# The last layer takes raw rows, and mean and scale are put in behind its products

**Profiler page.** One profiled execution on the slowest core, in us unless ns is written; L12 is line 12 of the kernel. 1 busy time (PEld: TensorE's weight loads), 2 busy tenths in 40 slices (PEclk: granted clock), 3 DMA queues, 4 the chain that ended last, 5 costly groups with the idle time before them and its releaser, 6 DMA issues.

```text
span 271.2 us, 5491 instructions; the slowest of 8 cores (265.6 to 271.2 us)
## 1 busy us (share of the span) xinstructions
PE 249.3 (92%) x1973; PEld 187.8 (69%) x1973; DVE 202.6 (75%) x517; ACT 134.7 (50%) x281; POOL 141.0 (52%) x139
## 2 busy tenths in 40 slices
PE   5799993599999999999999999999999999998975
PEld 5586882587868776877688768876887688643553
DVE  0749977866996699669966996698669866995542
ACT  2446747236663667356745674456445744431200
POOL 5348510976287537753784468446844684340000
PEclk9779997599999999999999999999999999999997
DMA  6999999874989487949799989597956260060000
GB/s 151 294 341 299 306 339 322 266 222 146 308 256 364 126 307 239 357 140 306 237 327 300 282 295 345 182 265 259 350 177 232 48 263 4 0 228 7 0 2 19
DMA packets 15788, 60.44 MB, mean 223 GB/s; under 512 B 2417, under 2 KB 2802, under 8 KB 13458
## 3 DMA queue, kind: packets, MB, share of 16 engines
q1 hardware_dynamic: 15088, 59.26, 67.1%
q10 hardware_dynamic: 674, 0.83, 1.1%
HBM read 59.92 MB, written 0.16 MB: 222 GB/s over the span
## 4 chain that ended last, share of the span: by engine, by line
PE 64%; DVE 18%; issue 6%; DMA 5%; ACT 3%; POOL 2%; ACTq 0%; POOLq 0%; DVEq 0%
PE ps_o L915 10%; PE ps_p L734 10%; PE ps_p L735 9%; PE ps_p L736 9%; DVE cacc L1086 8%; PE ps_t L835 5%; PE ps_s L853 4%; DMA rows<-acs_rows 3%; PE ps_d L865 3%; DVE hid L1110 2%; PE ps_p L774 2%; DMA xt<-in_x_win 2%; DVE y_sum L1151 2%; DVE hcf L1119 2%; ACT cacc L571 2%
## 5 line engine op out<-in xcount | busy, mean ns | idle before, releaser
L1086 DVE SCALAR_TENSOR_TENSOR cacc<-ps_p,small,cacc 128x255 f32<-128x255 f32 (+2 forms) x240 | 92.2, 451 | 38.4 <-ACT cacc L571 38.2
L451 POOL TENSOR_TENSOR w_lo<-hid_raw,w_hi 128x512 fp32r<-128x512 f32 x64 | 81.2, 1290 | 72.3 <-ACT w_hi L541 72.3
L734 PE MATMUL ps_p<-h_hi,w_hi 128*128 128x256 f32 x288 | 86.4, 300 | 3.4 <-POOL w_lo L451 3.3
L735 PE MATMUL ps_p<-h_hi,w_lo 128*128 128x256 f32 x288 | 82.6, 287 | 0.0
L736 PE MATMUL ps_p<-h_lo,w_hi 128*128 128x256 f32 x288 | 82.4, 286 | 0.0
L734 PEld LDWEIGHTS ps_p<-h_hi,w_hi 128*128 128x128 f32 x288 | 56.3, 196 | 5.4 <-issue 3.6
L735 PEld LDWEIGHTS ps_p<-h_hi,w_lo 128*128 128x128 f32 x288 | 56.4, 196 | 0.1
L736 PEld LDWEIGHTS ps_p<-h_lo,w_hi 128*128 128x128 f32 x288 | 56.2, 195 | 0.0
L571 ACT ACTIVATE cacc<-ps_p,small 128x256 f32<-128x256 f32 x80 | 39.2, 540 | 34.0 <-PE ps_p L736 33.5
L579 ACT ACTIVATE ps_p<-cacc 128x512 f32<-128x512 f32 (+1 forms) x40 | 22.8, 570 | 61.4 <-DVE cacc L1086 61.3
L541 ACT ACTIVATE w_hi<-hid_raw 128x512 fp32r<-128x512 f32 x64 | 36.6, 624 | 0.0
(11 more groups left out here) (186 smaller groups left out, 287.5 us busy)
## 6 DMA issues: line engine op xcount, KB each, us to landing
hid_raw<-in_w_hid SPq DMA_DIRECT2D x16, 1024.0 KB, 9.2
gate_raw<-in_w_gate SPq DMA_DIRECT2D x32, 512.0 KB, 6.2
wo_raw<-in_w_out SPq DMA_DIRECT2D x32, 512.0 KB, 6.3
bc_raw<-in_w_bc SPq DMA_DIRECT2D x8, 512.0 KB, 8.8
rows<-acs_rows SPq DMA_DIRECT2D x14, 128.0 KB, 8.0
ctx_raw<-in_ctx SPq DMA_DIRECT2D x1, 1024.0 KB, 10.4
wup<-in_w_up SPq DMA_DIRECT2D x1, 1024.0 KB, 10.4
xt<-in_x_win ACTq DMA_DIRECT2D x1, 256.0 KB, 5.5
```

Of the source, the lines that this page charges most:

```text
L451: nc.gpsimd.tensor_tensor(w_lo[:, n % WRING, :], raw_of(n)[0], w_hi[:, n % WRING, :].bitcast(F32), ALU.subtract).then_inc(w_lo_made, 1)
L734: nc.tensor.matmul(dst, hi, h_hi[:, k, :], start=first, stop=False)
L735: nc.tensor.matmul(dst, lo, h_hi[:, k, :], start=False, stop=False)
L1086: nc.vector.scalar_tensor_tensor(out=dst, in0=seen, scalar=conv_all[:, g, c, TAPS - 1 - j:TAPS - j], in1=dst, op0=ALU.mult, op1=ALU.add).t ...
```

**Starting point.**

- median of 3 runs: 272.31 us (271.43 to 273.42)
- profiled execution: 272.97 us
- its span, slowest core (7): 271.2 us
- spans of the 8 cores: 265.6 to 271.2 us
- PE, DVE, ACT, POOL busy: 92%, 75%, 50%, 52% of the span

**Task.**

```python
x = x + mamba2(layernorm(x))                              # 8192 inner channels, 8 groups, out projection
x = x + fake_quant(layernorm(x)) @ fake_quant(ctx)        # 512 x 512
n = layernorm(x)                                          # (x - mean) / sqrt(var + eps), per row
logits = n @ gate_w.T + expert_bias                       # 4 experts, the largest is chosen
d = einsum(n @ lora_A, lora_B)                            # rank 8, of the chosen expert only
x = x + n @ W_up.T + d
```

**Change tried.**

`acc` is turned, without mean and scale. With raw rows a, mean m and factor r the layer is r (a W - m colsum(W)) + a. The column sums of `wup` are formed by products with ones, copied into a 33rd row of `lb`, and -m is a 33rd column of `zm`. For the 36 small columns the column mean is subtracted from `wz` itself. The factor r is spread over 128 partitions by a one-column product and applied to the finished sums in the last VectorE operation, which adds `acc`, spread over 128 partitions by the identity into `acc_w`. Two of the four products for the sums of `wup` stand between the last group's products, the others behind the join, and three blocks of `keep_warm` are dropped or shortened. In the last group the sum of squares goes from ahead of the third output product to behind it.

```diff
-        lb = put("lb", [LORA, D_MODEL])
+        lb = put("lb", [LORA + 1, D_MODEL])
...
+            act.wait_ge(*pe_tail.until("w_sums"))
+            act_tail.did(nc.scalar.copy(lb[LORA:LORA + 1, :], ps_g[LORA:LORA + 1, :]), "up_sums")
             act.wait_ge(*pe_tail.until("lvl1_turned"))
...
-            act.wait_ge(*pe_tail.until("n_turned"))
+            act.wait_ge(*pe_tail.until("acc_turned"))
             act_tail.did(nc.scalar.copy(n_tt[:].rearrange("d k t -> d (k t)"), ps_t[0][:, 0:KT * OWN]), "nt_kept")
+            act.wait_ge(*pe_tail.until("acc_spread"))
+            act_tail.did(nc.scalar.copy(acc_w[:], ps_p[1][:, 0:HALF]), "acc_w")
...
+            def sum_up(k):
+
+                pe.wait_ge(ffn_in, 48)
+                pe.wait_ge(gate_made, GROUPS)
+                nc.tensor.matmul(ps_g[0:OWN, :], one_row[:, 0:OWN], wup[:, k, :], start=(k == 0), stop=(k == KT - 1))
+
+            def sum_small():
+                for k in range(KT):
+                    ins = nc.tensor.matmul(ps_d[:, P:P + NZ], one_row[:, 0:P], wz[:, k, :], start=(k == 0),
+                                           stop=(k == KT - 1))
+                pe_tail.did(ins, "w_sums")
...
-                        keep_warm(ps_p[0], WARM_UP // 4)
+                        sum_up(0)
                         from_old(LAST, (1,))
                         among_own(LAST, range(HB // 2, HB))
                         turn_last_y(0)
+                        sum_up(1)
                         project_out(LAST, range(1))
                         turn_last_y(1)
                         project_out(LAST, range(1, 2))
+                        project_out(LAST, range(2, 3))
                         sum_squares(LAST)
-                        project_out(LAST, range(2, 4))
+                        project_out(LAST, range(3, 4))
                         column_sums()
...
-            keep_warm(ps_s, WARM_UP * 5 // 4)
+            sum_up(2)
+            sum_up(3)
+            sum_small()
+            keep_warm(ps_s, WARM_UP // 2)
...
             pe.wait_ge(*vec_tail.until("acc"))
+            for k in range(KT):
+                ins = nc.tensor.transpose(ps_t[0][:, k * OWN:(k + 1) * OWN], acc[:, k * P:(k + 1) * P],
+                                          ident[0:OWN, 0:OWN])
+            pe_tail.did(ins, "acc_turned")
             for to, c in halves:
-                nc.tensor.matmul(ps_s[to, 0:HALF], ident[0:OWN, 0:OWN], acc[:, c], start=True, stop=False)
-            keep_warm(ps_p[0], WARM_UP // 4)
-            pe.wait_ge(*vec_tail.until("nrm"))
-            for k in range(KT):
-                ins = nc.tensor.transpose(ps_t[0][:, k * OWN:(k + 1) * OWN], nrm[:, k * P:(k + 1) * P],
-                                          ident[0:OWN, 0:OWN])
-            pe_tail.did(ins, "n_turned")
+                ins = nc.tensor.matmul(ps_p[1][to, 0:HALF], ident[0:OWN, 0:OWN], acc[:, c], start=True, stop=True)
+            pe_tail.did(ins, "acc_spread")
...
                 if k == KT - 1:
+                    pe.wait_ge(*pool_tail.until("rstd1"))
+                    pe_tail.did(nc.tensor.matmul(ps_o[:, 0:1], pair[0:OWN, :], rstd2[:, 1:2], start=True, stop=True),
+                                "rstd_spread")
                     pe.wait_ge(*vec_tail.until("zm"))
-                    pe_tail.did(nc.tensor.transpose(ps_t[1][0:LORA, 0:OWN], zm[:], ident[0:OWN, 0:OWN]), "zm_turned")
+                    pe_tail.did(nc.tensor.transpose(ps_t[1][0:LORA + 1, 0:OWN], zm[:], ident[0:OWN, 0:OWN]),
+                                "zm_turned")
...
+            after(pe_tail, "w_sums")
+            tail(nc.vector.scalar_tensor_tensor(out=wz[:], in0=ps_d[:, P:P + NZ].unsqueeze(1).to_broadcast([P, KT, NZ]),
+                                                scalar=-1.0 / D_MODEL, in1=wz[:], op0=ALU.mult, op1=ALU.add), "wz")
             after(vec_tail, "col")
...
-            tail(nc.vector.tensor_scalar(nrm[:], acc[:], mv2[:, 1, 0:1], rstd2[:, 1:2], ALU.subtract, ALU.mult), "nrm")
+            tail(nc.vector.tensor_scalar_mul(zm[:, LORA:LORA + 1], mv2[:, 1, 0:1], -1.0), "nmean")
...
-            tail(nc.vector.tensor_tensor(logits[:], ps_d[0:OWN, LORA:NZ], cst[0:OWN, 4:8], ALU.add), "logits")
+            tail(nc.vector.scalar_tensor_tensor(out=logits[:], in0=ps_d[0:OWN, LORA:NZ], scalar=rstd2[:, 1:2],
+                                                in1=cst[0:OWN, 4:8], op0=ALU.mult, op1=ALU.add), "logits")
...
+            after(pe_tail, "rstd_spread")
+            tail(nc.vector.tensor_copy(rstd_w[:], ps_o[:, 0:1]), "rstd_w")
...
-            tail(nc.vector.tensor_copy(res[:], ps_s[:, 0:HALF]), "res")
+            tail(nc.vector.scalar_tensor_tensor(out=res[:], in0=ps_s[:, 0:HALF], scalar=rstd_w[:, 0:1], in1=acc_w[:],
+                                                op0=ALU.mult, op1=ALU.add), "res")
```

More of the change, by code:

```diff
@@ L149, in decoder_program @@
         col = put("col", [OWN, D_MODEL], at=early)
-        nrm = put("nrm", [OWN, D_MODEL], at=early)
         top[0] = max(top[0], early[0])
@@ L202, in decoder_program @@
         turn = put("turn", [OWN, EXPERTS])
-        zm = put("zm", [OWN, LORA])
-        zm_t = put("zm_t", [LORA, OWN])
+        zm = put("zm", [OWN, LORA + 1])
+        zm_t = put("zm_t", [LORA + 1, OWN])
+        acc_w = put("acc_w", [P, HALF])
+        rstd_w = put("rstd_w", [P, 1])
         res = put("res", [P, HALF])
@@ L287, in decoder_program @@
         lvl2_made = sem("lvl2_made")
-        pe_tail = Steps(sem("pe_tail"), ("col", "joined", "lvl1_turned", "row", "x", "n_turned", "z", "zm_turned",
-                                         "ffn"))
-        act_tail = Steps(sem("act_tail"), ("acc", "affine", "lvl1_kept", "nt_kept"))
+        pe_tail = Steps(sem("pe_tail"), ("col", "joined", "w_sums", "lvl1_turned", "row", "x", "acc_turned", "acc_spread",
+                                         "z", "rstd_spread", "zm_turned", "ffn"))
+        act_tail = Steps(sem("act_tail"), ("acc", "affine", "up_sums", "lvl1_kept", "nt_kept", "acc_w"))
         pool_tail = Steps(sem("pool_tail"), ("rstd0", "rstd1"))
         vec_tail = Steps(sem("vec_tail"), (
-            "stats0", "aggr0", "var0", "naff", "aff0", "aff1", "col", "lvl1", "acc_col", "rsum", "acc_row", "acc",
-            "stats1", "aggr1", "var1", "nrm", "logits", "lmax", "hit", "first", "chosen", "zm", "zm_t", "res"))
+            "stats0", "aggr0", "var0", "naff", "aff0", "aff1", "col", "lvl1", "wz", "acc_col", "rsum", "acc_row", "acc",
+            "stats1", "aggr1", "var1", "nmean", "logits", "lmax", "hit", "first", "chosen", "zm", "rstd_w", "zm_t", "res"))
         def has(g):
@@ L406, in _ @@
                 if g == 4:
-                    for dst, src in ((wup, w_up), (wz, w_z), (lb, lora_b)):
-                        sp.dma_start(dst[:], src).then_inc(ffn_in, 16)
+                    for dst, src in ((wup[:], w_up), (wz[:], w_z), (lb[0:LORA], lora_b)):
+                        sp.dma_start(dst, src).then_inc(ffn_in, 16)
             sp.wait_ge(*vec_tail.until("res"))
@@ L1002, in _ @@
             pe_tail.did(ins, "row")
+            pe.wait_ge(*act_tail.until("up_sums"))
             for k in range(KT):
@@ L1011, in _ @@
             pe.wait_ge(*vec_tail.until("acc"))
+            for k in range(KT):
+                ins = nc.tensor.transpose(ps_t[0][:, k * OWN:(k + 1) * OWN], acc[:, k * P:(k + 1) * P],
+                                          ident[0:OWN, 0:OWN])
+            pe_tail.did(ins, "acc_turned")
             for to, c in halves:
-                nc.tensor.matmul(ps_s[to, 0:HALF], ident[0:OWN, 0:OWN], acc[:, c], start=True, stop=False)
-            keep_warm(ps_p[0], WARM_UP // 4)
-            pe.wait_ge(*vec_tail.until("nrm"))
-            for k in range(KT):
-                ins = nc.tensor.transpose(ps_t[0][:, k * OWN:(k + 1) * OWN], nrm[:, k * P:(k + 1) * P],
-                                          ident[0:OWN, 0:OWN])
-            pe_tail.did(ins, "n_turned")
+                ins = nc.tensor.matmul(ps_p[1][to, 0:HALF], ident[0:OWN, 0:OWN], acc[:, c], start=True, stop=True)
+            pe_tail.did(ins, "acc_spread")
             pe.wait_ge(*act_tail.until("nt_kept"))
-            pe.wait_ge(ffn_in, 48)
             for k in range(KT):
@@ L1027, in _ @@
                 if k == KT - 1:
+                    pe.wait_ge(*pool_tail.until("rstd1"))
+                    pe_tail.did(nc.tensor.matmul(ps_o[:, 0:1], pair[0:OWN, :], rstd2[:, 1:2], start=True, stop=True),
+                                "rstd_spread")
                     pe.wait_ge(*vec_tail.until("zm"))
-                    pe_tail.did(nc.tensor.transpose(ps_t[1][0:LORA, 0:OWN], zm[:], ident[0:OWN, 0:OWN]), "zm_turned")
+                    pe_tail.did(nc.tensor.transpose(ps_t[1][0:LORA + 1, 0:OWN], zm[:], ident[0:OWN, 0:OWN]),
+                                "zm_turned")
                 for to, c in halves:
-                    nc.tensor.matmul(ps_s[to, 0:HALF], n_tt[:, k, :], wup[:, k, c], start=False, stop=False)
```

(12 more changed lines are left out.)

**Predicted.** One dependent chain over 64 rows after the last group sets the end. 2.3 us off, less about 0.2 and a few hundredths, gives 2.1, or up to 3.0 with the clock: 272.3 to about 269.6 us, range 268.0 to 271.2.

**Outcome.** Change in run time: -1.1%.

The changed kernel takes 269.95 us (268.79 to 271.21, 9 runs), the kernel before in the same series 272.63 us (271.43 to 274.85, 9 runs). The ratio is 0.9887 with a 95% interval of 0.9852 to 0.9922, so 1.1% faster: 3.1 us by the ratio, 2.7 us by the two medians. The profiled execution took 268.79 us and its slowest core spans 267.0 us, against 272.97 and 271.2 us before. The cores reach the tail at different times, so stretches are compared within a core, from one event of it to the next. In some executions the cores of one die run several per cent slower at a lower clock; ratios and means leave these out.

The account below looks back on a forecast made before the run.

Parts of the forecast that it names:

- 2.3 us leave the chain: Start of the last layer: transposes of raw `acc` no longer wait for statistics, root and `nrm`, starting near 260.03, not 262.33.
- Added on the chain, 0.2 us for spreading the root and a few hundredths for wider operations: Last layer: the one-column product spreading the root costs about 0.2 us, wider logits and result operations a few hundredths.
- it no longer delays anything: Logits of the last layer: the root, until 261.70, precedes the small products' end near 261.95, so it costs no time.
- The column sums replace warm-up products: TensorE: column sums of the weights take the place of warm-up products; no time was put down for this.
- The moved sum of squares: no gain, no loss: Last group: its root is ready at about 251.4, just before the last output product ends at 251.5; zero change.
- The fall of the clock probably goes too, 2.1 to 3.0 us in all: Slowest core's tail: the new order closes two idle TensorE stretches, so half clock probably goes; total gain 2.1 to 3.0 us.
- the clock's part: Last layer, slowest core: gain from keeping full clock, beyond 2.1 us; the next core, clock kept, stood only 0.9 us lower.
- the part without the clock: Tail chain after the last group: the sum of savings and additions with the clock left out, 2.1 us.

**Why the prediction was right.**

The change makes the kernel 1.1% faster (272.63 to 269.95 us in the medians; ratio 0.9887, 0.9852 to 0.9922, which is 3.1 us). The main cause is that the turn of `acc`, with which the last layer starts, comes 0.06 us behind `acc` instead of 2.36, and it acts in two ways: it takes 1.9 us out of a dependent chain on every core, and it closes the idle stretches around which TensorE's clock fell on some cores, worth 1.5 us on those. A step ahead of it gives 0.34 us back. The forecast was 269.6 us, in a range of 268.0 to 271.2.

- **"2.3 us leave the chain": right.** The turn starts 0.06 us after `acc`, 2.36 before. When the turn in the changed kernel was made to wait again for the root of the statistics, with warm-up products (products that nobody reads) in that wait so that the clock stays full, it started 1.96 us after `acc`, the stretch from the end of `acc` to the end of `res` (the last VectorE operation) went from 5.21 to 7.09 us and the time from 269.95 to 272.10 us.
- **"Added on the chain, 0.2 us for spreading the root and a few hundredths for wider operations": nearly right.** From the start of the small products to the turn of `zm` it is 2.16 us, 1.99 before on a full-clock core. Two causes end together there. The logits wait for the root: the small products end at 260.80, the root at 260.85, and the logits start at 260.95, 0.81 us after the small products start (0.69 before, on a full-clock core). The forecast had the small products end about 0.25 us behind the root; they ended 0.05 us ahead of it, so "it no longer delays anything" was off by a tenth. And in the changed kernel with that wait put back, where the root came early and the logits started after 0.70 us, the turn of `zm` (the masked adapter values) still came after 2.15 us, behind the product that spreads the root. The last VectorE operation is 0.05 us longer and starts 0.79 us after the adapter products start, 0.70 before; the two copies between TensorE's steps cost another 0.06 us. The whole stretch fell by 1.92 us where 2.1 had been forecast.
- **"The column sums replace warm-up products", at no cost: wrong, 0.34 us.** The prediction placed the VectorE and ScalarE additions correctly in gaps but did not add up TensorE's queue behind the join. The two sums of `wup` (1.72 us in the chain of waits), the small sums (1.01) and 22 warm-up products (1.23) make 3.96 us, where 55 warm-up products took 3.24. That is 0.72 us more, and TensorE had stood idle for only 0.37 us there before. TensorE was at work until 256.21, with the rounded levels ready since 255.75. With 14 warm-up products in place of 22 the turn of the levels came 0.34 us sooner. This term had been put at nothing.
- **"The moved sum of squares: no gain, no loss": right.** With the sum of squares put back alone, the last `osum` started 7.48 to 7.49 us behind the end of the last `hcf` (a VectorE product of the last group), as in both kernels.
- **"The fall of the clock probably goes too, 2.1 to 3.0 us in all": right, and the clock's part was probably sized too small.** On three of eight cores of the profiled execution before, PEclk (the granted share of the full clock) was 0.79 over the last stretch, which then took 8.6 us instead of 7.1; after the change it is 1.00 and 5.2 us on all eight. The prediction allowed up to 0.9 us for this, the distance to the next core in one trace. But the kernel before with nothing but 18 more warm-up products in its two idle stretches took 270.86 us against 272.75, 1.9 us less (1.2 to 2.6), and its eight cores were 1.1 us shorter on average. The changed kernel with the wait put back and the clock full, though, leaves only 1.0 us for the clock. Since a fall costs its core about 1.5 us, 1.0 to 1.5 us on the slowest core fits all of this; no run fixes it more closely.

The Trainium skill, "TensorE: Matmul & The Clock Gate", section "What's actually happening", knows two levels of the clock, half and full; the trace agrees, with a PEclk of 0.50 from 264 to 265 us on core 7 before and 1.00 on the cores that kept it.

By the rows the parts add up: 1.92 less 0.34 is 1.58 us on every core, and with the 1.47 us (8.6 less 7.13) of a core whose clock had fallen it is 3.05 us; 3.1 us were measured (2.1 to 4.0). On the average core the gain was 2.5 us. That the time came out within 0.4 us of the forecast is partly luck: the part without the clock was forecast at 2.1 us and was 1.6, the clock's part at about 0.6 and was 1.0 to 1.5, and the two misses offset each other. What stays open is how often each core's clock falls before the change; only one execution was profiled, with three falls, and the mean spans point to about six of eight cores, by an estimate.

**What to carry to other kernels.**

In a tail of dependent steps, look for statistics that are wanted only as a factor and an offset of a linear layer: feed the layer with raw rows and correct its sums, and the reduction and the root run beside the products. Before such a rewrite, fill the idle stretches of TensorE in the tail with products nobody reads; here that alone gave 1.9 us (1.2 to 2.6) for a two-line edit, against 3.1 us for the rewrite, which closes the same stretches. So the two gains overlap. When real products replace warm-up products, add up the new queue in microseconds and cut the warm-up until it ends before the next operand is ready.

**What the hardware showed that was not expected.**

- TensorE had no idle stretch of more than 0.93 us in the last stretch and still lost its clock. On core 7 before it was busy for 1.83 of the 3.17 us from the end of `acc` to the fall to 0.50 at 263.14: an idle stretch of 0.93 us, 0.46 us of transposes, and then the second idle stretch, of 0.46 us, inside which the clock fell. On cores 0 and 5 the fall came 0.9 and 0.8 us behind the same two stretches, with the small products already running. Five other cores with the same idle stretches kept 1.00, and with both filled all eight did.
- A float32 product whose output lies in 64 partitions took almost as long as a pair of them. Two such products to different halves of the partitions ran side by side: eight records of 512 columns (four products) of the output projection took 1.87 us in the chain of waits, 0.23 us each. The four records of the column sums of `wup`, with no partner, took 1.72 us, 0.43 us each. The Trainium skill, "TensorE: Matmul & The Clock Gate", section "Why this matters for your kernels", says that products with a small M (few output partitions) run concurrently when their outputs lie in different column groups; the trace agrees, with 0.23 against 0.43 us.
- The last VectorE operation starts later after the same products once it has three things to wait for: 0.79 us after their start, 0.70 before. The chain of waits shows a step of its own there, on VectorE's queue (DVEq), which the kernel before doesn't have; the operation also became another one, and no run tells the two apart:

```profile
263.76 0.05 DVEq L1065
263.81 0.04 issue
263.85 0.48 DVE res L1457
```
